# Attention on VectorE: the reciprocal of a unit's row sums behind the mask and maximum of the next unit

## The chip, the cores and the metric

One core of a Trainium2 chip. The metric is the time of one launch in device microseconds (us). TensorE (PE, with its weight loads as PEld), VectorE (DVE), ScalarE (ACT), GpSimd (POOL) and SyncE (SP, which issues DMAs) run their own instruction streams in order, and wait for each other through semaphores.

## What is computed

Four layers, each added to its input: attention, a mixture of experts, a state space layer, and a soft mixture of experts. The change touches the attention alone (batch 2, 1024 rows, 256 columns, 16 query heads, 4 key heads, head size 128):

```python
q = (x @ Wq.T).reshape(b, s, H, DH)
k = (x @ Wk.T).reshape(b, s, KVH, DH)
v = (x @ Wv.T).reshape(b, s, KVH, DH)
q = q * cos + _rotate_half(q) * sin
k = k * cos + _rotate_half(k) * sin
...
scores = jnp.einsum('bhqd,bhkd->bhqk', q, k) * scale
mask = iq >= ik - WIN
scores = jnp.where(mask[None, None, :, :], scores, jnp.float32(-jnp.inf).astype(scores.dtype))
attn = jax.nn.softmax(scores, axis=-1)
out = jnp.einsum('bhqk,bhkd->bhqd', attn, v)
...
return out @ Wo.T
```

A row may look at all keys before it and at 128 behind it.

## The kernel before, in words

`attention_stage` goes through 8 rounds, one for each pair of a key head and a batch (`ROUNDS = B * KVH`). `by_rounds` writes out rounds 0, 1, 6 and 7, and runs rounds 2 to 5 from a loop with a register. A round has 4 query heads (0 to 3 here) of 8 units each, so 256 units in all. A unit is 128 query rows of one head: unit i of a head reads `keys_of(i)` keys, 256 for unit 0, 128 more for each one after it, and 1024 for units 6 and 7. "Unit (1, 3)" below is unit 3 of head 1 of a round, and "step (1, 3)" is the turn of each engine's loop over `u` with that unit.

What happens to a unit:

- PE: `scores` (L502), three split products for each 512 keys, into one of two PSUM score buffers. It waits until the exponentials of the unit two back have read that buffer.
- DVE: `row_max`, which adds the edge mask to 128 columns (L602, not for unit 7), then takes the row maxima (L604).
- ACT: `exps` (L687), exponentials into one of four buffers `probs`, with the row sums as a second, short instruction.
- DVE: `invert`, the reciprocals of the row sums (L609).
- POOL: `normalize` (L759), which multiplies the unit's probabilities by them.
- PE: `transposes` (L512), 128 columns at a time, into two PSUM banks `tbank`; up to four blocks are a "half". Halves are numbered through a round, and the even ones go to bank 0, the odd ones to bank 1.
- DVE copies the even halves out (L562), ACT the odd ones (L564), in `copy_halves`. The next half in the same bank waits for that copy.
- PE: the product with V (L483), then with Wo (L491), in items set between the units.

The same round also prepares the queries of its next head, and in head 3 the keys and queries of the next round. One such item is a projection on PE (L474), a copy out on ACT (`copy_raw`, L664), a cosine product on DVE (`times_cos`, L574), two sine products on POOL (`times_sin`, L751), their sum on DVE (`add_turned`, L583), a rounding on ACT (`round_turned`, L672), and the rest on DVE (`rest_turned`, L591). The sum comes one step after the cosine product, the rest two steps after it. The items stand at units 1 and 5 of head 0, at units 2 and 4 of heads 1 and 2, and at units 1 to 4 of head 3 (not in round 7).

The order is written out by hand and is the same for each step. In the step of unit u, PE does the scores of u+1, the transposes of u-2, then the items; ACT copies the odd halves of u-2, does the exponentials of u+1, then roundings and copies for the items; POOL normalizes u, then does sine products; and DVE's order is in `one_round` (L621 on): `invert(u)`, `row_max(u+1)`, the copies of u-2, the rests, the sums and the cosine products that fall into the step, and in some steps of head 0 an addition of finished output to x (L618). Heads 1 and 3 have an even half in unit 1, with three blocks, so that step 3 of these two heads has a DVE copy, and in heads 0 and 2 it has none.

Of the kernel before, what the change touches and what calls it, by code (L numbers as in the profile page):

```python
# [49 lines left out]
def wait(eng, sem, count):  # L50

    if not isinstance(count, int) or count > 0:
        eng.wait_ge(sem, count)
# [211 lines left out]
def attention_stage(nc, x_sb, xT, ident, loaded, wqk_d, wo_d, values_d):  # L265
# [9 lines left out]
    def keys_of(i):  # L275
        return min(i + 1 + WIN // P, QT) * P
# [24 lines left out]
    def multiplied(u):  # L301
        h, i = units[u]
        found = []
        if i == LAG:
            found += [("o", 0, h - 1, 1)] if h else last_items[:1]
        if h == 0 and i in (LAG + 1, LAG + 2):
            found += last_items[1:3] if i == LAG + 1 else last_items[3:]
        if i == GT + LAG:
            found.append(("o", 0, h, 0))
        return found  # L310
# [31 lines left out]
    with ExitStack() as ctx:  # L342
# [43 lines left out]
        def splits(it, b, u):  # L386
            return b == B - 1 and units[u] == (HG - 1, 0) and not (isinstance(it, int) and it + 1 == ROUNDS)

        def unit_after(it, b, u):
            if u + 1 < NU:  # L390
                return it, b, u + 1
            return None if isinstance(it, int) and it + 1 == ROUNDS else (it + 1, 1 - b, 0)

        def unit_before(it, b, u):
            if u >= LAG:
                return it, b, u - LAG
            return None if isinstance(it, int) and it == 0 else (it - 1, 1 - b, u - LAG + NU)
# [6 lines left out]
        def ropes(it, u):  # L404
            return [x for x in projected(u) if x[0] in "kq" and not not_there(it, x)] if u >= 0 else []

        with nc.Block() as block:
# [139 lines left out]
            def copy_halves(eng, it, u, which):  # L547

                h, i = units[u]
                g = i // GT  # L550
                for q, (v, j0, j1) in enumerate(halves):
                    if v == u and q % 2 == which:
                        wait(eng, half_done, it * NHALF + q + 1)

                        if h > 0:
                            wait(eng, item_done, place_of_product(it, h - 1, g) + 1)
                        elif not (isinstance(it, int) and it == 0):
                            wait(eng, item_done, place_of_product(it - 1, HG - 1, g) + 1)
                        dst = pT[g][:, j0:j1, (i % GT) * P:(i % GT + 1) * P]
                        src = tbank[which][:, 0:(j1 - j0) * P].rearrange("p (j c) -> p j c", c=P)  # L560
                        if which == 0:
                            nc.vector.tensor_copy(dst, src).then_inc(half_copied[0], 1)  # L562
                        else:
                            nc.scalar.activation(dst, src, ACT.Copy).then_inc(half_copied[1], 1)  # L564

            @block.vector
            def _(dve):
                def times_cos(it, x):
                    kind, d, h, c = x
                    r = rope_number(it + d, kind, h, c)  # L570
                    i = rope_number(0, kind, h, c) % 2
                    table = 0 if kind == "k" else 2
                    wait(dve, raw_copied, r + 1)
                    nc.vector.tensor_tensor(rc[i][:, :], raw[i][:, :],  # L574
                                            rope[:, table, c * BANK:(c + 1) * BANK], ALU.mult).then_inc(cos_done, 1)

                def add_turned(it, x):
                    kind, d, h, c = x
                    r = rope_number(it + d, kind, h, c)
                    i = rope_number(0, kind, h, c) % 2  # L580
                    wait(dve, cos_done, r + 1)
                    wait(dve, sin_done, r * 2 + 2)
                    nc.vector.tensor_tensor(rc[i][:, :], rc[i][:, :], rs[i][:, :], ALU.add).then_inc(turned, 1)  # L583

                def rest_turned(it, b, x):
                    kind, d, h, c = x
                    r = rope_number(it + d, kind, h, c)
                    i = rope_number(0, kind, h, c) % 2
                    hi, lo = turned_parts(b, x)
                    wait(dve, rounded, r + 1)  # L590
                    nc.vector.tensor_tensor(lo, rc[i][:, :], hi, ALU.subtract).then_inc(rope_done, 1)  # L591

                def split_weights(owner):
                    wait(dve, w_rounded, owner + B)
                    nc.vector.tensor_tensor(w[1][:, :, :], w_in[:, :, :], w[0][:, :, :], ALU.subtract).then_inc(w_split, B)

                def row_max(it, b, u):
                    h, i = units[u]
                    wait(dve, score_done, it * NU + u + 1)
                    if i + 1 < QT:  # L600
                        edge = score[u % 2][:, (i + 1) * P:(i + 2) * P]
                        nc.vector.tensor_tensor(edge, edge, mask[:, :], ALU.add).then_inc(masked, 1)  # L602
                        wait(dve, masked, it * NMASK + h * (QT - 1) + i + 1)
                    nc.vector.tensor_reduce(nmax[:, u % NP:u % NP + 1], score[u % 2][:, 0:keys_of(i)], AX.X, ALU.max,  # L604
                                            negate=True).then_inc(max_done, 1)

                def invert(it, u):
                    wait(dve, exp_done, it * NU + u + 1)
                    nc.vector.reciprocal(rinv[:, u % NP:u % NP + 1], rsum[:, u % NP:u % NP + 1]).then_inc(rinv_done, 1)  # L609
# [11 lines left out]
                def one_round(it, b):  # L621
                    for u in range(NU):
                        after, before = unit_after(it, b, u), unit_before(it, b, u)
                        invert(it, u)
                        if after:
                            row_max(*after)
                        if before:
                            copy_halves(dve, before[0], before[2], 0)
                        for x in ropes(it, u - 2):
                            rest_turned(it, b, x)  # L630
                        for x in ropes(it, u - 1):
                            add_turned(it, x)
                        for x in ropes(it, u):
                            times_cos(it, x)
                        if splits(it, b, u):
                            split_weights(it + 1)
                        for x in multiplied(u):
                            if x[0] == "w":
                                add_output(it, b, x)
# [2103 lines left out]
```

## Time and profile before

| what | us |
|---|---|
| median of three runs | 3274.86 (3269.99 to 3281.89) |
| the profiled execution | 3278.96 |
| its span, first to last instruction | 3277.2 |
| the attention's units, about | 57 to 1121 |
| PE busy over the span | 2771.2 (85%) |
| DVE busy over the span | 2198.1 (67%) |
| ACT busy over the span | 1649.6 (50%) |
| POOL busy over the span | 1357.0 (41%) |

The profiled execution lies 4.1 us above the median of the runs, and 1.8 us of its time lie outside the span. Shares over the whole span mix four layers; what the change is worth must be read between 57 and 1121 us. A group of instructions by line gives the busy time, the mean of one instruction, and the idle time of its engine just ahead, with what ended it. In the timeline a row gives start, duration, engine, line, operation and tiles, how many instructions were put together, and in brackets the idle time ahead with its releaser. Where rows of one engine overlap by some hundredths, the engine took in the next instruction before the last one had ended.

### The profile page before, as it was taken

How to read it: one execution, taken by the hardware profiler on the slowest of the kernel's cores; microseconds unless marked ns; L12 is line 12 of the kernel's file. 1: busy time of each engine (PE TensorE's matmuls, PEld its weight loads, DVE VectorE, ACT ScalarE, POOL GpSimd, SP SyncE). 2: the span in 40 equal slices, each digit the busy share in tenths (PEclk: the TensorE clock that was granted, in tenths of full speed). 3: DMA queues.
4: the chain of work that ended last, by engine and by line, in shares of the span. 5: the costliest groups of instructions: out<-in, count | busy, mean ns of one | idle time of the engine just before them, and what ended most of it. 6: DMA issues, size and time to landing. Idle time of an engine off the chain costs nothing. (4 is left out here: it accounts for less than half of the span.)

```text
span 3277.2 us, 49982 instructions
## 1 busy us (share of the span) xinstructions
PE 2771.2 (85%) x16112; PEld 2198.5 (67%) x16112; DVE 2198.1 (67%) x3777; ACT 1649.6 (50%) x3284; POOL 1357.0 (41%) x1263
## 2 busy tenths in 40 slices
PE   6988998999989719992469999999999982889798
PEld 5666766666667518992358888888888871556598
DVE  5666556556675426674669999999999958333354
ACT  4444434444343304440348777777787851344443
POOL 3655556556464230003026666666666652000100
PEclk9999999999999859996679999999999995899899
DMA  4000000000000033221223333333333321223222
GB/s 146 1 7 7 15 8 1 23 7 1 13 1 1 26 136 113 89 94 59 73 90 104 119 111 108 117 104 117 118 100 121 99 84 40 65 65 88 79 104 89
DMA packets 168558, 224.70 MB, mean 69 GB/s; under 512 B 12384, under 2 KB 137312, under 8 KB 163424
## 3 DMA queue, kind: packets, MB, share of 16 engines
q1 hardware_dynamic: 165216, 213.02, 19.7%
q0 software_dynamic: 3072, 8.39, 0.8%
q8 instruction: 131, 2.15, 0.3%
q14 instruction: 139, 1.14, 0.1%
HBM read 178.38 MB, written 42.99 MB: 68 GB/s over the span
## 5 line engine op out<-in xcount | busy, mean ns | idle before, releaser
L759 POOL TENSOR_TENSOR attn_probs<-attn_probs,attn_rinv 128x1024 f32<-128x1024 f32 (+6 forms) x256 | 355.8, 1397 | 311.4 <-DVE attn_rinv L609 302.2
L687 ACT ACTIVATE attn_probs<-attn_score,attn_nmax 128x1024 f32<-128x1024 f32 (+6 forms) x256 | 213.7, 835 | 239.8 <-DVE attn_nmax L604 233.4
L502 PE MATMUL attn_score<-attn_kT,attn_qT 128*128 128x512 f32 (+3 forms) x1248 | 309.5, 377 | 16.8 <-ACT attn_probs L687 14.2
L483 PE MATMUL attn_bank<-attn_pT,attn_V 128*128 128x512 f32 (+3 forms) x832 | 317.6, 533 | 0.9 <-ACT attn_pT L564 0.9
L751 POOL TENSOR_TENSOR attn_rs<-attn_raw,attn_in_rope 64x512 f32<-64x512 f32 x160 | 239.0, 1494 | 190.1 <-ACT attn_raw L664 183.8
L1826 ACT ACTIVATE ssm_decay<-ssm_decay,ssm_tab 128x128 f32<-128x128 f32 x1024 | 312.2, 392 | 0.0
L512 PE MATMUL attn_tbank<-main_ident,attn_probs 128*128 128x128 f32 x1376 | 204.8, 282 | 84.0 <-DVE attn_pT L562 66.6
L483 PEld LDWEIGHTS attn_bank<-attn_pT,attn_V 128*128 128x128 f32 x832 | 159.5, 196 | 151.4 <-issue 130.7
L502 PEld LDWEIGHTS attn_score<-attn_kT,attn_qT 128*128 128x128 f32 x1248 | 217.5, 191 | 55.0 <-issue 12.7
L1743 PE MATMUL ssm_ybank<-ssm_wout,ssm_yg 128*128 128x256 f32 x1024 | 245.4, 383 | 2.5 <-issue 2.5
L512 PEld LDWEIGHTS attn_tbank<-main_ident,attn_probs 128*128 128x128 f32 x1376 | 160.2, 144 | 122.9 <-issue 53.5
L1698 PE MATMUL ssm_gbank<-mamba_xT,ssm_wg 128*128 128x256 f32 x1536 | 234.6, 301 | 8.5 <-DVE ssm_gate L1900 8.5
L1885 DVE SCALAR_TENSOR_TENSOR ssm_cv<-ssm_xbank,mamba_conv,ssm_cv 128x1021 f32<-128x1021 f32 x183 | 233.0, 1273 | 10.8 <-ACT ssm_cv L1800 10.1
L604 DVE TENSOR_REDUCE attn_nmax<-attn_score 128x1 f32<-128x1024 f32 (+6 forms) x256 | 223.1, 871 | 7.9
L1698 PEld LDWEIGHTS ssm_gbank<-mamba_xT,ssm_wg 128*128 128x128 f32 x1536 | 196.6, 190 | 38.9 <-issue 38.8
L1743 PEld LDWEIGHTS ssm_ybank<-ssm_wout,ssm_yg 128*128 128x128 f32 x1024 | 188.1, 192 | 26.0 <-issue 4.1
L1686 PE MATMUL ssm_xbank<-mamba_xT,ssm_wx 128*128 128x512 f32 x732 | 185.1, 402 | 0.0
L2022 POOL TENSOR_TENSOR ssm_scaled<-ssm_state,ssm_tab 128x512 f32<-128x512 f32 x96 | 107.3, 1118 | 157.5 <-DVE ssm_state L1939 115.2
L2026 POOL TENSOR_TENSOR ssm_tmp<-ssm_sq 128x256 f32<-128x256 f32 x128 | 139.9, 1093 | 74.2 <-ACT ssm_sq L1835 74.2
L564 ACT ACTIVATE attn_pT<-attn_tbank 128x512 f32<-128x512 f32 (+3 forms) x208 | 108.3, 521 | 120.4 <-PE attn_tbank L512 120.4
L1920 DVE SCALAR_TENSOR_TENSOR ssm_dbanks<-ssm_xct,ssm_skip,ssm_dbanks 128x128 f32<-128x128 f32 x512 | 144.1, 349 | 32.6 <-PE ssm_dbanks L1728 31.2
L602 DVE TENSOR_TENSOR attn_score<-attn_score,attn_in_mask 128x128 f32<-128x128 f32 x224 | 64.6, 289 | 150.7 <-PE attn_score L502 150.7
(283 smaller groups left out, 6198.6 us busy)
## 6 DMA issues: line engine op xcount, KB each, us to landing
ssm_decay<-sums_rows SPq DMA_DIRECT2D x128, 512.0 KB, 3.7
ssm_eacb<-decay_rows SPq DMA_DIRECT2D x224, 128.0 KB, 3.0
ffn_w_in<-moe_w_dram SPq DMA_DIRECT2D x16, 1024.0 KB, 5.9
logit_rows<-soft_logits SPq DMA_DIRECT2D x32, 512.0 KB, 3.2
comb_logits<-logit_rows SPq DMA_DIRECT2D x16, 1024.0 KB, 4.8
moe_in<-disp_zeros SPq DMA_DIRECT2D x4, 1280.0 KB, 8.5
ffn_rows<-moe_in SPq DMA_DIRECT2D x8, 640.0 KB, 7.0
moe_out<-ffn_result SPq DMA_DIRECT2D x8, 640.0 KB, 6.5
```

Of the source, the lines that this page charges most:

```text
L483: last = nc.tensor.matmul(out[:, q0:], V[b][:, j, :], pT[c][:, j, q0:], start=(j == 0), stop=(j == nb - 1))
L502: last = nc.tensor.matmul(score[u % 2][:, c0:c1], qp[:, i * P:(i + 1) * P], kp[:, c0:c1], start=(n == 0), stop=(n == 2))
L512: last = nc.tensor.transpose(tbank[q % 2][:, (j - j0) * P:(j - j0 + 1) * P], probs[u % NP][:, j * P:(j + 1) * P], ident[:, :])
L604: nc.vector.tensor_reduce(nmax[:, u % NP:u % NP + 1], score[u % 2][:, 0:keys_of(i)], AX.X, ALU.max, negate=True).then_inc(max_done, 1)
L687: nc.scalar.activation(probs[u % NP][:, 0:keys_of(i)], score[u % 2][:, 0:keys_of(i)], ACT.Exp, bias=nmax[:, u % NP:u % NP + 1], scale=1.0, ...
L751: nc.gpsimd.tensor_tensor(rs[i][lo:lo + DH // 2, :], raw[i][half, :], rope[half, table, c * BANK:(c + 1) * BANK], ALU.mult).then_inc(sin_d ...
L759: nc.gpsimd.tensor_tensor(row, row, rinv[:, u % NP:u % NP + 1].broadcast_to([P, keys_of(i)]), ALU.mult)\
L1686: last = nc.tensor.matmul(k.bank[:, c * BANK:(c + 1) * BANK], w[:, k.q, d, :], x[:, d, t0:t0 + BANK], start=(n == 0), stop=(n == len(todo) ...
L1698: last = nc.tensor.matmul(gbank[:, c * GB:(c + 1) * GB], w[:, d, q * P:(q + 1) * P], x[:, d, t0:t0 + GB], start=(n == 0), stop=(n == len(t ...
L1743: last = nc.tensor.matmul(ybank[:, k.j * D:(k.j + 1) * D], yg[k.j][:, c, :], wout[k.par][:, c, :], start=(c == 0), stop=(c == GC - 1))
L1826: last = nc.scalar.activation(decay[k.j][:, h, :], decay[k.j][:, h, :], ACT.Relu, scale=-1.0, bias=k.table(0)[:, h:h + 1])
L1885: ins = v.scalar_tensor_tensor(k.cv[:, lag:], k.bank[:, 0:S - lag], k.weight(t), k.cv[:, lag:], ALU.mult, ALU.add)
```

## The change

`one_round` of DVE calls `row_max` of the next unit ahead of `invert` of this unit. Nothing else is changed; no instruction is added or left out, and the waits of each instruction stay its own. In the last step of the last round there is no next unit, so that one reciprocal stays where it was.

```diff
                 def one_round(it, b):
                     for u in range(NU):
                         after, before = unit_after(it, b, u), unit_before(it, b, u)
-                        invert(it, u)
                         if after:
                             row_max(*after)
+                        invert(it, u)
                         if before:
                             copy_halves(dve, before[0], before[2], 0)
                         for x in ropes(it, u - 2):
```

Of the five engines DVE's order alone differs. Steps (1, 3) and (1, 4) of round 0 on DVE before (L609 is `invert`, L602 and L604 are `row_max`, L562 the copy of a half, L583 a sum, L591 a rest):

```order
L609 RECIPROCAL attn_rinv<-attn_rsum 128x1
L602 TENSOR_TENSOR attn_score<-attn_score,attn_in_mask 128x128
L604 TENSOR_REDUCE attn_nmax<-attn_score 128x1
L562 COPY attn_pT<-attn_tbank 128x3x128
L583 TENSOR_TENSOR attn_rc<-attn_rc,attn_rs 128x512
L609 RECIPROCAL attn_rinv<-attn_rsum 128x1
L602 TENSOR_TENSOR attn_score<-attn_score,attn_in_mask 128x128
L604 TENSOR_REDUCE attn_nmax<-attn_score 128x1
L591 TENSOR_TENSOR attn_qT<-attn_rc,attn_qT 128x512
```

And now:

```order
L602 TENSOR_TENSOR attn_score<-attn_score,attn_in_mask 128x128
L604 TENSOR_REDUCE attn_nmax<-attn_score 128x1
L609 RECIPROCAL attn_rinv<-attn_rsum 128x1
L562 COPY attn_pT<-attn_tbank 128x3x128
L583 TENSOR_TENSOR attn_rc<-attn_rc,attn_rs 128x512
L602 TENSOR_TENSOR attn_score<-attn_score,attn_in_mask 128x128
L604 TENSOR_REDUCE attn_nmax<-attn_score 128x1
L609 RECIPROCAL attn_rinv<-attn_rsum 128x1
L591 TENSOR_TENSOR attn_qT<-attn_rc,attn_qT 128x512
```

The reciprocal now stands right ahead of the copy, the sum and the rest, where the maximum stood.

Step (1, 6) of round 0 and the start of step (1, 7) on DVE before:

```order
L609 RECIPROCAL attn_rinv<-attn_rsum 128x1
L604 TENSOR_REDUCE attn_nmax<-attn_score 128x1
L562 COPY attn_pT<-attn_tbank 128x4x128
L591 TENSOR_TENSOR attn_qT<-attn_rc,attn_qT 128x512
L609 RECIPROCAL attn_rinv<-attn_rsum 128x1
L602 TENSOR_TENSOR attn_score<-attn_score,attn_in_mask 128x128
L604 TENSOR_REDUCE attn_nmax<-attn_score 128x1
```

And now:

```order
L604 TENSOR_REDUCE attn_nmax<-attn_score 128x1
L609 RECIPROCAL attn_rinv<-attn_rsum 128x1
L562 COPY attn_pT<-attn_tbank 128x4x128
L591 TENSOR_TENSOR attn_qT<-attn_rc,attn_qT 128x512
L602 TENSOR_TENSOR attn_score<-attn_score,attn_in_mask 128x128
L604 TENSOR_REDUCE attn_nmax<-attn_score 128x1
L609 RECIPROCAL attn_rinv<-attn_rsum 128x1
```

Between the reciprocal and the rest there is now one copy instead of a maximum and a copy.

## Rows read from the trace of the kernel before

**Rows 1.** Three stretches: us, PE, PEld, DVE, ACT, POOL busy, PEclk, DMA.
```profile
60.00:1110.00 1050.00, 942.82 (x4367) 689.93 (x4366) 645.51 (x1199) 456.62 (x937) 582.44 (x408) 0.98 0.03 8
638.70:642.60 3.90, 3.84 (x17) 2.57 (x18) 3.52 (x6) 2.76 (x6) 3.74 (x3) 1.00 0.00 0
699.90:706.20 6.30, 6.26 (x17) 3.81 (x17) 5.62 (x7) 2.73 (x6) 4.74 (x4) 0.59 0.00 1
```

**Rows 2.** Waits, 60 to 1110 us: who waited for whom, total, times, longest.
```profile
PE attn_tbank L512 <- DVE attn_pT L562: 66.6, 58, 4.8
```

**Rows 3.** VectorE by line, 60 to 1110 us: busy, mean ns, idle before, releasers.
```profile
L583 DVE TENSOR_TENSOR attn_rc<-attn_rc,attn_rs 128x512 f32<-128x512 f32 x76 | 96.5, 1270 | 36.6 <-POOL attn_rs L751 36.6
L602 DVE TENSOR_TENSOR attn_score<-attn_score,attn_in_mask 128x128 f32<-128x128 f32 x222 | 64.1, 289 | 150.7 <-PE attn_score L502 150.7
...
L609 DVE RECIPROCAL attn_rinv<-attn_rsum 128x1 f32<-128x1 f32 x255 | 40.2, 158 | 34.7 <-ACT attn_probs L687 31.7 <-issue 2.2
```

**Rows 4.** Timeline, round 4, head 1, units 3 to 5: start, us, idle before.
```profile
627.38 1.25 POOL L759 TENSOR_TENSOR attn_probs<-attn_probs,attn_rinv 128x640 f32<-128x640 f32 x1 [0.16 <-POOL attn_rs L751]
...
630.56 0.96 DVE L604 TENSOR_REDUCE attn_nmax<-attn_score 128x1 f32<-128x768 f32 x1
...
631.44 0.55 DVE L562 COPY attn_pT<-attn_tbank 128x384 f32<-128x384 f32 x1
...
631.90 0.68 DVE L583 TENSOR_TENSOR attn_rc<-attn_rc,attn_rs 128x512 f32<-128x512 f32 x1
...
632.58 0.16 DVE L609 RECIPROCAL attn_rinv<-attn_rsum 128x1 f32<-128x1 f32 x1
...
632.82 1.47 POOL L759 TENSOR_TENSOR attn_probs<-attn_probs,attn_rinv 128x768 f32<-128x768 f32 x1 [4.19 <-DVE attn_rinv L609]
...
635.89 0.69 DVE L574 TENSOR_TENSOR attn_rc<-attn_raw,attn_in_rope 128x512 f32<-128x512 f32 x1 [1.05 <-ACT attn_raw L664]
...
638.03 0.68 DVE L562 COPY attn_pT<-attn_tbank 128x512 f32<-128x512 f32 x1
...
638.76 0.88 PE L512 MATMUL attn_tbank<-main_ident,attn_probs 128*128 128x128 f32 x6 [1.69 <-DVE attn_pT L562]
```

**Rows 5.** Timeline, round 4, head 3: a VectorE sum beside a GpSimd product.
```profile
693.54 1.72 POOL L759 TENSOR_TENSOR attn_probs<-attn_probs,attn_rinv 128x768 f32<-128x768 f32 x1 [0.16 <-POOL attn_rs L751]
...
693.85 1.95 DVE L583 TENSOR_TENSOR attn_rc<-attn_rc,attn_rs 128x512 f32<-128x512 f32 x1
```

**Rows 6.** Timeline, round 4, head 3, units 3 to 6.
```profile
687.73 0.68 DVE L591 TENSOR_TENSOR attn_kT<-attn_rc,attn_kT 128x512 fp32r<-128x512 f32 x1
...
688.33 0.68 DVE L583 TENSOR_TENSOR attn_rc<-attn_rc,attn_rs 128x512 f32<-128x512 f32 x1
...
699.94 1.54 PE L512 MATMUL attn_tbank<-main_ident,attn_probs 128*128 128x128 f32 x6 [4.39 <-DVE attn_pT L562]
```

**Rows 7.** Timeline, round 6 (written out), heads 1 and 2, step of unit 6.
```profile
907.82 1.20 DVE L604 TENSOR_REDUCE attn_nmax<-attn_score 128x1 f32<-128x1024 f32 x1
907.98 1.89 POOL L759 TENSOR_TENSOR attn_probs<-attn_probs,attn_rinv 128x1024 f32<-128x1024 f32 x1 [0.70 <-DVE attn_rinv L609]
...
909.54 0.88 DVE L591 TENSOR_TENSOR attn_qT<-attn_rc,attn_qT 128x512 fp32r<-128x512 f32 x1
...
911.88 1.07 PE L512 MATMUL attn_tbank<-main_ident,attn_probs 128*128 128x128 f32 x8 [0.64 <-DVE attn_pT L562]
...
937.54 1.15 DVE L591 TENSOR_TENSOR attn_qT<-attn_rc,attn_qT 128x512 fp32r<-128x512 f32 x1
```

**Rows 8.** Timeline, round 4, step (1, 6) and the start of head 2.
```profile
641.49 2.23 DVE L591 TENSOR_TENSOR attn_qT<-attn_rc,attn_qT 128x512 fp32r<-128x512 f32 x1
...
647.42 0.17 DVE L609 RECIPROCAL attn_rinv<-attn_rsum 128x1 f32<-128x1 f32 x1 [0.76 <-ACT attn_probs L687]
...
648.46 0.68 DVE L562 COPY attn_pT<-attn_tbank 128x512 f32<-128x512 f32 x1
...
649.19 0.44 PE L512 MATMUL attn_tbank<-main_ident,attn_probs 128*128 128x128 f32 x2 [0.40 <-DVE attn_pT L562]
```

## The prediction, made before the changed kernel was run

> **What bounds the kernel now.** I read the stretches first. From 60 to 1110 us, the attention's units, PE is busy for 942.82 of 1050 us at a granted clock of 0.98, DVE for 645.51 and POOL for 582.44 [rows 1]. So PE sets the pace there, and what any change can give or take is PE's waiting, about 107 us, or an addition to it. The waits come next: PE's largest is the transposes' wait for DVE's copy out of the bank they want to write, 66.6 us in 58 pieces [rows 2]. Whatever moves these copies moves the end, and a copy stands on DVE behind the maximum of its step and behind the rope work of the step before. Third, DVE by line: its reciprocal waits for the exponentials 31.7 us in all, its mask waits for scores 150.7 us, and the sum L583 is busy 96.5 us with a mean of 1270 ns [rows 3], though one alone takes 0.68 us [rows 4]. The timeline tells why: a sum that begins 0.31 us after a POOL product does not end until 0.54 us behind the product's end (693.54 + 1.72 = 695.26, and 693.85 + 1.95 = 695.80) [rows 5]. Sums and rests read two operands from SBUF; copies and masks read PSUM and keep their durations.
>
> **The change, part by part.** Nothing is added or removed. All 255 moved reciprocals go behind a mask and a maximum. I cost three consequences.
>
> *First, the wait for the exponentials no longer stands ahead of the maximum.* At the start of head 2 the reciprocal waits 0.76 us, the maximum and the copy follow, and PE waits 0.40 us for that copy [rows 8]. With the scores already there, the maximum starts ahead of that wait and the copy is out some 0.5 us sooner, so PE's wait goes: 0.40 in each of 8 rounds, 3.2 us. The rest of the 31.7 us is (31.7 - 8 x 0.76) / 8 = 3.2 us a round. Most of it lies where DVE has time before its copy is wanted; of this I take a tenth, 0.3 us a round, 2.4 us. The gain is 5.6 us; its bounds are 0 and 31.7 us [rows 3]. What is late next there is PE's own work.
>
> *Second, POOL now starts its product right when DVE comes to a sum or a rest.* POOL begins 0.08 us after a reciprocal has ended (632.58 + 0.16, then 632.82) [rows 4]. Before, the maximum stood between, and POOL was through or well on its way by the time of the rope work. In heads 1 and 3 step 3 has a copy ahead of the rope work, which is just long enough to let POOL go first. Head 1: the maximum ends at 630.56 + 0.96 = 631.52; before, the product of unit 3 had run long before, from 627.38 for 1.25 us. Now the reciprocal takes the copy's place at 631.44, POOL runs from 631.68 to 632.93, the copy starts 0.09 us later than it did (631.53), and the sum would start at 631.99, inside the product. By the measured hold it ends at 632.93 + 0.54 = 633.47 instead of 632.58: 0.89 us late. The next reciprocal no longer stands behind it, which gives back the 0.09, so the next mask is 0.8 us late. Queued behind it are the next maximum, ACT's exponentials, ACT's copy of the projection, the cosine product at 635.89 and the copy at 638.03, on which PE already waits 1.69 us [rows 4]: this is on the path, 8 x 0.8 = 6.4 us. Head 3 has the same step with a rest and a sum, 687.73 and 688.33 [rows 6]; the rest is held first and the sum follows, 0.89 us late. ACT's rounding, its copy of the next projection and the cosine product wait for that sum, up to the copy for which PE waits 4.39 us [rows 6]. That is in 7 rounds, as round 7 prepares nothing: 6.2 us. Together 12.6 us. The bounds: 0, if something else covers the late sum, and 15 times the longest hold in the rows, 2.23 - 0.68 = 1.55 [rows 8], or 23 us. I stay with the worked 0.8 and 0.89, since the product's width is known at both places. Where step 3 has no copy, in heads 0 and 2, the sum or rest starts 0.15 us ahead of POOL and goes free: nothing.
>
> The Trainium skill (SBUF — State Buffer, section "Who interferes with whom") says that a DVE instruction with two SBUF inputs and a GpSimd instruction that reads SBUF exclude each other for a whole instruction, by order of start. By it the held one would run its full 0.68 us behind the product, 0.14 more than the rows have, and the sum below would be about 3 us higher; it speaks against this change.
>
> *Third, the rest in step 6 of the written-out rounds 0, 1, 6 and 7.* In head 1 POOL starts at 907.98 beside the maximum of 1.20 us and the rest waits for its end, to 910.42 [rows 7]. Now the maximum comes first, from about 907.74 to 908.94, POOL starts at about 909.10 and ends at 910.99, and the rest at 911.53: 1.1 us late, 1.0 without the reciprocal behind it. The next maximum and copy follow, and PE waits for that copy 0.64 us already [rows 7]: 4 x 1.0 = 4.0 us. In head 2 the rest at 937.54 [rows 7] is late by as much, but I know no DVE wait of PE behind it and take 0.7: 4 x 0.7 = 2.8 us. Bounds: 0 and 8 x 1.1 = 9. In the loop's rounds POOL has two products queued there and the rest is held for 2.23 us in any case [rows 8]: nothing new.
>
> The sum is 12.6 + 6.8 - 5.6 = 13.8 us. POOL's later start I otherwise cost at nothing: a product has two steps until its transposes. Where the mask waits for scores the product moves by several us (627.38 to 631.68 in the case above), and if that cover is too short PE waits for POOL instead. On the profiled execution the sum is 3278.96 + 13.8 = 3292.8; the median of the runs is 4.1 below it, so I forecast 3274.86 + 13.8 = 3289 us. With its terms at three quarters or one and a half their size the likeliest case spans about 3281 to 3299. No change means within 0.3%, 9.8 us, about what a measurement of this kernel can tell.
>
> **The rivals.**
>
> *Faster:* the ring of exponentials, reciprocal, maximum and next exponentials paces the small units at each head's start, and freeing it pays nearly everywhere. For it: 31.7 us of waits [rows 3] and the 0.40 in rows 8. Against it: the large waits of PE stand behind cosine products that wait for ACT [rows 4], not behind reciprocals. Freeing half of the 31.7 with the holds covered gives 3259 us, all of it 3243. It decides from where the gain is over three times my 5.6 us, or where POOL turns out to start too late to meet the sums. Chance 0.12.
>
> *No change to be measured:* the late sums are covered, because ACT reaches the next projection late anyway, and half of the second and third parts arrives: 19.4 / 2 - 5.6 = 4 us, 3279 us. For it: ACT and PE both wait there, and one row can't exclude that another path is as late. Against it: PE's wait behind that chain is 1.69 and 4.39 us [rows 4, 6]. Chance 0.26.
>
> *Slower by much more:* the longer waits also lower PE's clock. Behind the wait of 4.39 us the granted clock is 0.59 over 6.3 us, between its levels of 1.2 and 2.4 GHz; behind that of 1.69 us it is 1.00 [rows 1, 4, 6]. The latter becomes 2.5 us and nothing here shows on which side that falls. At 0.59 PE's 6.26 us would have been 3.7 at full clock, so up to 2.6 us a place; in 8 rounds, with half absorbed, 10 us more: 3299 us, at most 3309. The Trainium skill (TensorE: Matmul & The Clock Gate, Part 1) has the array at half clock after little activity, and so counts for this rival. POOL's lateness as a new wait of PE would give as much: some 24 places where the mask waits long, at 0.4 us each. Chance of both 0.18.
>
> That the change doesn't do what it says is out: DVE's order shows every reciprocal but the last behind the maximum.
>
> **How the numbers follow.** The likeliest case has 0.44, the slower one 0.18, both slower by over 0.3%: 0.62. Same 0.26, faster 0.12. The range reaches from 3266, half way into the faster case, to 3308, nearly the end of the slow one, and leaves out about 0.15.
>
> **What would show it.** Right: the reciprocals' wait for exponentials nearly gone, the mask's wait about as before; in step 3 of heads 1 and 3 a sum or rest of about 1.5 us instead of 0.68, ending 0.54 us behind a POOL product; PE's waits of 1.69 and 4.39 us grown by some 0.8; the wait of 0.40 at head 2 gone; L583 and L591 with higher means. Wrong: sums and rests of unchanged length, PE's total idle time in the stretch smaller than before, or large waits of PE for POOL.

## The result, and the profile after

| | before | changed |
|---|---|---|
| median (runs) | 3276.31 us (4: 3269.99 to 3281.89) | 3297.45 us (4: 3294.39 to 3299.14) |
| ratio, 95% interval | | 1.0062 (1.0048 to 1.0076) |
| the profiled execution | 3278.96 | 3299.14 |

The change makes the kernel 21 us slower; the forecast was 3289, the range 3266 to 3308. (It started from 3274.86, the median of three runs of before; a fourth run moved that by 1.45 us.) The profiled executions differ by 20.2 us. To see where they lie, I cut the span at the first scores matmul (L502) and at the end of the attention's last instruction (an addition on L618). Of before (windows: us, then PE, PEld, DVE, ACT, POOL busy, PEclk, DMA share, GB/s):

```profile
56.73:1122.10 1065.37, 955.94 (x4425) 700.82 (x4423) 650.12 (x1208) 459.11 (x942) 582.69 (x408) 0.98 0.03 9
1122.10:3277.20 2155.10, 1777.12 (x11536) 1466.71 (x11536) 1519.80 (x2493) 1167.86 (x2305) 761.97 (x843) 0.91 0.29 95
```

Of the changed kernel, the same view:

```profile
55.30:1139.05 1083.75, 956.81 (x4425) 702.76 (x4423) 691.12 (x1208) 457.18 (x942) 588.06 (x408) 0.97 0.03 9
1139.05:3297.40 2158.35, 1781.24 (x11536) 1469.35 (x11536) 1519.89 (x2493) 1167.47 (x2305) 761.59 (x843) 0.90 0.30 95
```

The length less PE's busy time is **PE's waiting in the attention**: 1065.37 - 955.94 = 109.43 us before, 126.94 changed, 17.5 more. PE's own work grew by 0.9, the attention began 1.4 earlier, and the layers behind it took 3.3 longer: 17.5 + 0.9 - 1.4 + 3.3 = 20.3, the difference within rounding. DVE is busy 41 us more with the same 1208 instructions. By line, DVE from 60 to 1110 us of the changed kernel (as in [rows 3]):

```profile
L583 DVE TENSOR_TENSOR attn_rc<-attn_rc,attn_rs 128x512 f32<-128x512 f32 x76 | 103.2, 1358 | 29.3 <-POOL attn_rs L751 29.3
L591 DVE TENSOR_TENSOR attn_qT<-attn_rc,attn_qT 128x512 fp32r<-128x512 f32 x62 | 85.8, 1385 | 0.0
L602 DVE TENSOR_TENSOR attn_score<-attn_score,attn_in_mask 128x128 f32<-128x128 f32 x221 | 64.8, 293 | 170.1 <-PE attn_score L502 169.6
L574 DVE TENSOR_TENSOR attn_rc<-attn_raw,attn_in_rope 128x512 f32<-128x512 f32 x76 | 62.3, 820 | 87.8 <-ACT attn_raw L664 87.8
L609 DVE RECIPROCAL attn_rinv<-attn_rsum 128x1 f32<-128x1 f32 x254 | 38.7, 152 | 0.0
```

The reciprocal's wait for exponentials, 31.7 us in [rows 3], is gone from the list, and part of it has moved to the mask (150.7 to 169.6). Sums, rests and cosine products, the three forms with two SBUF operands, are longer: the sums by 6.7 us in all, the rests of queries from a mean of 975 ns to 1385, the cosine products from 692 to 820. PE's waits in that stretch (as in [rows 2]):

```profile
PE attn_tbank L512 <- DVE attn_pT L562: 77.7, 46, 4.8
PE attn_score L502 <- ACT attn_probs L687: 24.0, 19, 2.2
PE attn_tbank L512 <- ACT attn_pT L564: 9.8, 8, 2.2
PE attn_bank L474 <- DVE attn_w L595: 5.5, 3, 2.0
PE attn_tbank L512 <- POOL attn_probs L759: 4.9, 12, 0.6
```

The wait for DVE's copies grew by 11.1 us, that of scores for exponentials to 24.0. The wait for POOL's products is 4.9 us in all: POOL does start late, and it costs next to nothing.

**Head 1, step 3** (timeline of the changed kernel, round 4; the place of [rows 4]):

```profile
639.38 0.96 DVE L604 TENSOR_REDUCE attn_nmax<-attn_score 128x1 f32<-128x768 f32 x1
...
640.25 0.15 DVE L609 RECIPROCAL attn_rinv<-attn_rsum 128x1 f32<-128x1 f32 x1
640.32 0.54 DVE L562 COPY attn_pT<-attn_tbank 128x384 f32<-128x384 f32 x1
...
640.48 1.25 POOL L759 TENSOR_TENSOR attn_probs<-attn_probs,attn_rinv 128x640 f32<-128x640 f32 x1 [4.47 <-DVE attn_rinv L609]
...
640.77 1.51 DVE L583 TENSOR_TENSOR attn_rc<-attn_rc,attn_rs 128x512 f32<-128x512 f32 x1
...
642.21 0.28 DVE L602 TENSOR_TENSOR attn_score<-attn_score,attn_in_mask 128x128 f32<-128x128 f32 x1
...
644.93 1.66 PE L502 MATMUL attn_score<-attn_kT,attn_qT 128*128 128x512 f32 x6 [0.63 <-ACT attn_probs L687]
...
648.33 0.87 PE L512 MATMUL attn_tbank<-main_ident,attn_probs 128*128 128x128 f32 x6 [1.74 <-DVE attn_pT L562]
```

Read it as a race: the reciprocal releases POOL at 640.48, the copy keeps DVE until 640.77, and the sum then lies inside the product. It ends at 642.28, 0.55 us behind the product's end at 641.73. The mask and maximum behind it are late, so are ACT's exponentials, and PE's scores of unit 7 wait 0.63 us for these. The wait of 1.69 us in [rows 4] has hardly grown (1.74), since the scores have already waited ahead of it.

**Head 2, steps 3 and 4** (the same view):

```profile
668.65 0.67 DVE L583 TENSOR_TENSOR attn_rc<-attn_rc,attn_rs 128x512 f32<-128x512 f32 x1
...
668.81 1.62 POOL L759 TENSOR_TENSOR attn_probs<-attn_probs,attn_rinv 128x640 f32<-128x640 f32 x1 [4.73 <-DVE attn_rinv L609]
...
670.57 0.15 DVE L609 RECIPROCAL attn_rinv<-attn_rsum 128x1 f32<-128x1 f32 x1
670.64 0.67 DVE L562 COPY attn_pT<-attn_tbank 128x512 f32<-128x512 f32 x1
...
670.80 1.47 POOL L759 TENSOR_TENSOR attn_probs<-attn_probs,attn_rinv 128x768 f32<-128x768 f32 x1 [0.37 <-DVE attn_rinv L609]
671.23 1.59 DVE L591 TENSOR_TENSOR attn_qT<-attn_rc,attn_qT 128x512 fp32r<-128x512 f32 x1
...
672.52 3.13 POOL L751 TENSOR_TENSOR attn_rs<-attn_raw,attn_in_rope 64x512 f32<-64x512 f32 x2 [0.25 <-ACT attn_raw L664]
...
672.74 1.79 DVE L574 TENSOR_TENSOR attn_rc<-attn_raw,attn_in_rope 128x512 f32<-128x512 f32 x1
...
676.31 0.44 PE L512 MATMUL attn_tbank<-main_ident,attn_probs 128*128 128x128 f32 x2 [1.84 <-DVE attn_pT L562]
```

And before, at the same place:

```profile
661.06 1.47 POOL L759 TENSOR_TENSOR attn_probs<-attn_probs,attn_rinv 128x768 f32<-128x768 f32 x1 [4.41 <-DVE attn_rinv L609]
...
662.86 0.68 DVE L591 TENSOR_TENSOR attn_qT<-attn_rc,attn_qT 128x512 fp32r<-128x512 f32 x1
...
664.00 0.69 DVE L574 TENSOR_TENSOR attn_rc<-attn_raw,attn_in_rope 128x512 f32<-128x512 f32 x1 [0.46 <-ACT attn_raw L664]
664.12 3.04 POOL L751 TENSOR_TENSOR attn_rs<-attn_raw,attn_in_rope 64x512 f32<-64x512 f32 x2 [1.60 <-ACT attn_raw L664]
...
666.47 0.44 PE L512 MATMUL attn_tbank<-main_ident,attn_probs 128*128 128x128 f32 x2 [0.85 <-DVE attn_pT L562]
```

Step 3 has no copy: the sum starts 0.16 us ahead of POOL and takes 0.67, and it is POOL's product that is longer (1.62, against 1.25 in head 1). Step 4 has a copy: the rest is held to 1.59 us, and because it ends late, the cosine product comes 0.22 us behind the sine instead of 0.12 ahead of it and is held as well, 1.79 instead of 0.69. PE's wait grows from 0.85 to 1.84 us, in all 8 rounds. The prediction does not have this place.

**Head 1, step 6 of round 6** (the place of [rows 7]):

```profile
924.34 1.89 POOL L759 TENSOR_TENSOR attn_probs<-attn_probs,attn_rinv 128x1024 f32<-128x1024 f32 x1 [1.83 <-DVE attn_rinv L609]
924.77 2.01 DVE L591 TENSOR_TENSOR attn_qT<-attn_rc,attn_qT 128x512 fp32r<-128x512 f32 x1
...
928.25 1.06 PE L512 MATMUL attn_tbank<-main_ident,attn_probs 128*128 128x128 f32 x8 [1.78 <-DVE attn_pT L562]
```

The rest takes 2.01 us instead of 0.88 and ends 0.55 behind the product; PE's wait is 1.78 instead of 0.64. But of the written-out rounds only round 6 looks like this. In rounds 0, 1 and 7 the rest takes 2.01 us as well, and PE's wait is 0.51, 0.50 and 0.49, less than before. PE in round 1, and in round 6 for comparison:

```profile
240.09 0.85 PE L512 MATMUL attn_tbank<-main_ident,attn_probs 128*128 128x128 f32 x6 [1.92 <-DVE attn_pT L562]
240.77 4.88 PE L483 MATMUL attn_bank<-attn_pT,attn_V 128*128 128x512 f32 x10
...
247.79 1.06 PE L512 MATMUL attn_tbank<-main_ident,attn_probs 128*128 128x128 f32 x8 [0.50 <-DVE attn_pT L562]
```

```profile
920.56 0.85 PE L512 MATMUL attn_tbank<-main_ident,attn_probs 128*128 128x128 f32 x6 [1.92 <-DVE attn_pT L562]
921.24 3.18 PE L483 MATMUL attn_bank<-attn_pT,attn_V 128*128 128x512 f32 x10
```

The two products with V, as windows:

```profile
240.77:245.65 4.88, 4.88 (x14) 2.53 (x13) 4.88 (x5) 2.10 (x4) 3.05 (x2) 0.65 0.00 0
921.24:924.42 3.18, 3.18 (x14) 1.91 (x13) 3.18 (x4) 1.10 (x3) 1.35 (x2) 1.00 0.02 5
```

In both rounds PE has waited 0.66 us for exponentials and 1.92 for a copy. In round 1 the product with V then takes 4.88 us at a granted clock of 0.65, between its levels of 1.2 and 2.4 GHz; in round 6 it takes 3.18 at 1.00. A PE that is late itself waits less for the late copy. Why round 6 kept its clock is not shown.

### The profile page after: what moved, and what is told of

It reads as the page before. It is cut to its first block and busy times, and to the rows that moved or that the text cites. A ratio compares the mean times of both kernels' runs of the same rounds, so it can differ in the third digit from the quotient of the medians.

```text
span 3297.4 us, 49982 instructions
## 1 busy us (share of the span) xinstructions
PE 2774.6 (84%) x16112; PEld 2202.0 (67%) x16112; DVE 2239.2 (68%) x3777; ACT 1647.3 (50%) x3284; POOL 1362.0 (41%) x1263
## 5 line engine op out<-in xcount | busy, mean ns | idle before, releaser
L759 POOL TENSOR_TENSOR attn_probs<-attn_probs,attn_rinv 128x1024 f32<-128x1024 f32 (+6 forms) x256 | 364.8, 1431 | 397.0 <-DVE attn_rinv L609 391.5
L502 PE MATMUL attn_score<-attn_kT,attn_qT 128*128 128x512 f32 (+3 forms) x1248 | 309.8, 378 | 25.5 <-ACT attn_probs L687 25.2
L502 PEld LDWEIGHTS attn_score<-attn_kT,attn_qT 128*128 128x128 f32 x1248 | 217.9, 191 | 63.1 <-ACT attn_probs L687 15.0
L604 DVE TENSOR_REDUCE attn_nmax<-attn_score 128x1 f32<-128x1024 f32 (+6 forms) x256 | 223.5, 873 | 7.7
L602 DVE TENSOR_TENSOR attn_score<-attn_score,attn_in_mask 128x128 f32<-128x128 f32 x224 | 65.6, 293 | 171.3 <-PE attn_score L502 170.7
L1920 DVE SCALAR_TENSOR_TENSOR ssm_dbanks<-ssm_xct,ssm_skip,ssm_dbanks 128x128 f32<-128x128 f32 x512 | 144.2, 350 | 36.6 <-PE ssm_dbanks L1728 35.2
```

The source lines that it names most:

```text
L502: last = nc.tensor.matmul(score[u % 2][:, c0:c1], qp[:, i * P:(i + 1) * P], kp[:, c0:c1], start=(n == 0), stop=(n == 2))
L759: nc.gpsimd.tensor_tensor(row, row, rinv[:, u % NP:u % NP + 1].broadcast_to([P, keys_of(i)]), ALU.mult)\
```

## The experiments

Three theories stood at first. **A**, the prediction's: sums and rests are held by POOL where the reciprocal releases POOL while a copy occupies DVE. **B**: the reciprocals' lateness costs by itself, through POOL. **C**: the ring of exponentials, reciprocal and maximum paces the small units, and freeing it pays more than A says. `first` is true in the steps that keep the order of before:

```diff
+                        first = u % QT > 2 or bool(ropes(it, u - 1) or ropes(it, u - 2))
+                        if first:
+                            invert(it, u)
                         if after:
                             row_max(*after)
-                        invert(it, u)
+                        if not first:
+                            invert(it, u)
```

The measured numbers of each kernel are in this table: length and busy time come from a window over each kernel's attention as above, "waiting" is their difference, and "behind" is the span from the attention's end. These four columns are of one profiled execution each; the medians and ratios are of all runs. Beside e1 to e4 the median of before was 3278.23 us (16 runs), beside e5 to e8 3277.30 (22), beside e9 to e11 3275.39 (17).

| kernel | length | PE busy | waiting | behind | median | ratio to before (95%) |
|---|---|---|---|---|---|---|
| before | 1065.37 | 955.94 | 109.4 | 2155.1 | 3276.31 | |
| changed | 1083.75 | 956.81 | 126.9 | 2158.4 | 3297.45 | 1.0062 (1.0048 to 1.0076) |
| e1_small_units | 1060.27 | 957.29 | 103.0 | 2146.3 | 3265.36 | 0.9967 (0.9954 to 0.9981) |
| e2_not_at_rope | 1059.53 | 956.48 | 103.1 | 2156.2 | 3262.06 | 0.9945 (0.9931 to 0.9958) |
| e3_not_at_step3 | 1070.89 | 953.82 | 117.1 | 2159.5 | 3284.09 | 1.0020 (1.0011 to 1.0029) |
| e4_invert_last | 1053.94 | 950.54 | 103.4 | 2147.9 | 3261.04 | 0.9947 (0.9933 to 0.9960) |
| e5_not_at_2_4 | 1083.00 | 964.04 | 119.0 | 2152.9 | 3293.31 | 1.0050 (1.0037 to 1.0063) |
| e6_not_at_five | 1059.00 | 953.46 | 105.5 | 2147.1 | 3271.29 | 0.9983 (0.9973 to 0.9993) |
| e7_only_step3 | 1072.62 | 951.52 | 121.1 | 2154.0 | 3285.08 | 1.0026 (1.0017 to 1.0035) |
| e8_behind_cosine | 1105.09 | 959.29 | 145.8 | 2152.7 | 3317.22 | 1.0127 (1.0113 to 1.0142) |
| e9_not_at_step6 | 1077.28 | 958.17 | 119.1 | 2155.2 | 3289.68 | 1.0041 (1.0027 to 1.0054) |
| e10_best | 1050.59 | 951.52 | 99.1 | 2152.5 | 3262.23 | 0.9962 (0.9949 to 0.9974) |
| e11_only_2_4 | 1066.87 | 954.23 | 112.6 | 2154.8 | 3278.53 | 1.0010 (1.0001 to 1.0019) |

Where the waiting lies is told by a second table. It puts PE's waiting, from the same executions, to the step of PE's loop in which it falls, and adds up the eight rounds. A loss from step 3 of heads 1 and 3 shows in (1, 6) and (3, 6), one from step 4 of head 2 in (2, 6), one from step 6 of heads 1 and 2 in (2, 0) and (3, 0); (2, 2) is the wait of 0.40 us in [rows 8]. What an edit leaves alone repeats well: from (2, 0) to (3, 0) e7 and before agree within 0.1 us.

| kernel | (1, 6) | (2, 0) | (2, 2) | (2, 6) | (2, 7) | (3, 0) | (3, 6) | all others |
|---|---|---|---|---|---|---|---|---|
| before | 13.6 | 5.7 | 3.6 | 6.5 | 1.9 | 2.8 | 40.9 | 34.4 |
| changed | 19.8 | 6.4 | 0.0 | 14.7 | 0.0 | 4.0 | 46.4 | 35.5 |
| e1_small_units | 13.7 | 5.8 | 0.0 | 6.6 | 1.9 | 2.8 | 40.9 | 31.4 |
| e3_not_at_step3 | 14.3 | 10.3 | 0.1 | 14.8 | 0.0 | 3.0 | 40.3 | 34.4 |
| e7_only_step3 | 19.2 | 5.7 | 3.6 | 6.5 | 1.9 | 2.8 | 46.7 | 34.7 |
| e5_not_at_2_4 | 19.7 | 5.1 | 0.1 | 6.6 | 1.9 | 5.9 | 46.2 | 33.5 |
| e11_only_2_4 | 13.6 | 5.8 | 3.6 | 14.3 | 0.0 | 1.0 | 40.8 | 33.7 |
| e9_not_at_step6 | 19.7 | 4.4 | 0.0 | 14.7 | 0.0 | 1.4 | 44.7 | 34.1 |
| e6_not_at_five | 14.3 | 5.8 | 0.1 | 6.5 | 1.9 | 2.7 | 40.2 | 34.0 |

**The gain alone.** e1 moves the reciprocal only in steps of units 0 to 2 without a sum or rest (the diff above); e2 in every step without a sum or rest (`first = bool(ropes(it, u - 1) or ropes(it, u - 2))`).

> Maximum ahead of the reciprocal only in steps of units 0 to 2 that have no sum and no rest (ten of a round's 32 steps); the old order in all others. Theory A (the loss comes from sums and rests that are held by a POOL product which the reciprocal now releases right ahead of them; the gain is the exponentials' wait): 3 to 6 us below the kernel before, PE's wait of 0.40 us at head 2's start gone, no sum or rest longer than before. Rival B (the loss comes from POOL's later products, for which PE waits): within 2 us of before, as the products of these units are late too. Rival C (the ring of exponentials, reciprocal and maximum paces the small units): 10 to 16 us below.

> Maximum ahead of the reciprocal in every step but those with a sum or a rest. Theory A: 3 to 8 us below the kernel before, sums and rests as long as before (L583 and L591 means about 1.27 and 1.0 us). Rival B: 0 to 6 us above before, since about half of the late products stay late.

Both are faster, and by more than A said: 13 and 16 us by the medians, where A had 3 to 6 and 3 to 8. By its time e1 lies in C's range. But PE's waiting fell by 6.4 and 6.3 us, where the prediction had 5.6: by the waiting, nearly all of the gain lies in the small units and has A's size, and C is not needed for it. The rest of e1's time lies behind the attention (2146.3 us against 2155.1), in code that is the same; more on that below. For e2 the rest isn't shown: its profiled execution, 3273.42 us, is the slowest of its five runs.

**Step 3 of heads 1 and 3.** e3 keeps the order of before there alone (`first = u in (QT + 3, 3 * QT + 3)`); e7 is the reverse, the kernel before with only these two steps changed (`first = u not in (...)`).

> The changed order in every step but (1, 3) and (3, 3), which keep the reciprocal first. Theory A: about 12 us below the changed kernel (8 to 14), so 7 to 12 us above the one before; the sum of step (1, 3) takes 0.68 us again. Rival B: as the changed kernel, 20 us above before, because two steps of 32 change little of POOL's lateness.

> The order of before everywhere but in step 3 of heads 1 and 3, where the maximum goes first. Theory A (the held sums and rests of these two steps cost by themselves what the prediction has, 6.4 and 6.2 us): 12 us above before, 3288 to 3292, the sums' mean at 1.35 us as in the changed kernel, and no change elsewhere. Rival (they cost only together with the other moved steps, since PE waits at another place anyway): 0 to 5 us above before.

e3 takes 9.9 us of waiting away and is 13.4 us below the changed kernel; e7 adds 11.7 us of waiting and the sums have their mean of 1360 ns, but the time rises by 7.8 only; in the profiled execution PE's work took 4.4 us less. By step, (1, 6) and (3, 6) together rise by 11.4 us in e7 and fall by 11.6 in e3: by the waiting A's 12.6 is confirmed from both sides. By the time e7 lies between A and its rival. In e3 (2, 0) grows by 3.9 us, which is why its waiting falls by 9.9 only: without the hold of step 3, PE's product with V takes 3.18 us in round 1 again, and the wait of 1.78 us behind step 6 of head 1 stands in all four written-out rounds.

**Hold or lateness.** e4 puts the reciprocal even later, behind the copies, rests and sums, ahead of the cosine products; e8 behind these too.

```diff
                         if after:
                             row_max(*after)
-                        invert(it, u)
                         if before:
                             copy_halves(dve, before[0], before[2], 0)
                         for x in ropes(it, u - 2):
                             rest_turned(it, b, x)
                         for x in ropes(it, u - 1):
                             add_turned(it, x)
+                        invert(it, u)
                         for x in ropes(it, u):
                             times_cos(it, x)
```

> The reciprocal still later in each step: behind the maximum, the copy, the rests and the sums, ahead of the cosine products. Theory A: no sum or rest starts behind a fresh product, so most of the loss goes although POOL starts later than in the changed kernel: 5 us below to 5 us above the kernel before. Rival B: slower than the changed kernel, over 21 us above before, with PE's waits for POOL grown.

> The reciprocal behind maximum, copy, rests, sums and also the cosine product, which waits 1.0 to 2.0 us for ACT's copy of the projection. Theory A (only the holds cost, and POOL's lateness is covered): all sums, rests and cosine products at 0.68 to 0.7 us, which saves 8 x 1.0 us in step 4 of head 2 against the kernel with the reciprocal ahead of the cosine product: 3251 to 3259 us. Rival (a product that starts 2 to 3 us later makes PE wait for POOL): PE's transposes wait for POOL's products 10 us or more beyond the 4.4 of before, and the time is 3265 to 3285 us. I lean to between: 3258 to 3265.

In e4 every sum runs free (DVE by line, 60 to 1110 us), the waiting is 23.5 us below the changed kernel's, and it beats the kernel before by 17 us:

```profile
L574 DVE TENSOR_TENSOR attn_rc<-attn_raw,attn_in_rope 128x512 f32<-128x512 f32 x76 | 66.8, 879 | 89.3 <-ACT attn_raw L664 89.3
...
L583 DVE TENSOR_TENSOR attn_rc<-attn_rc,attn_rs 128x512 f32<-128x512 f32 x76 | 52.2, 687 | 38.1 <-POOL attn_rs L751 38.1
```

And of PE's waits in the same stretch:

```profile
PE attn_tbank L512 <- POOL attn_probs L759: 26.2, 40, 1.0
```

So B is not what makes the change slow. POOL's lateness exists all the same: PE's waits for POOL's products are 26.2 us in e4 where the changed kernel has 4.9, as B expected, but other waits fall by more. A's range, 5 us below to 5 above before, was missed too. By the waiting e4 is 6.0 us below before; in the profiled execution PE's work took 5.4 us less and the stretch behind the attention 7.2. What lateness can cost e8 shows, the slowest of all. Its sums and cosine products are at 688 and 692 ns, but (DVE by line, then PE's waits, 60 to 1110 us)

```profile
L583 DVE TENSOR_TENSOR attn_rc<-attn_rc,attn_rs 128x512 f32<-128x512 f32 x76 | 52.3, 688 | 135.1 <-POOL attn_rs L751 135.1
```

```profile
PE attn_tbank L512 <- POOL attn_probs L759: 74.9, 67, 3.1
PE attn_tbank L512 <- DVE attn_pT L562: 48.6, 16, 5.2
```

the reciprocal now waits for ACT's copy of the projection through the cosine product ahead of it, POOL's product and the sines queued behind it start late, and PE waits for POOL 74.9 us instead of 4.4. My expectation of 3258 to 3265 was wrong by over 50 us, and the rival, which had the kind of wait right, by over 30: I had priced POOL's lateness as covered, and forgot that POOL's queue carries the sines behind the product, for which the next sums wait (135.1 us instead of 36.6).

**Step 4 of head 2.** e5 is the changed kernel with the order of before there (`first = u == 2 * QT + 4`); e11 is the kernel before with that step alone changed.

> The changed order everywhere but in step 4 of head 2, which has the reciprocal ahead of the maximum again. Theory A (a rest behind a copy is held there, the cosine product behind it by the sine, and the copy that PE waits for comes late in all 8 rounds): the rest back from 1.59 to 0.68 us, the cosine product from 1.79 to 0.69, PE's wait in that step from 1.84 to about 0.8 us, 8 x 1.0 = 8 us, of which step 6 of the written-out rounds may take back up to 4: 4 to 8 us below the changed kernel, 3289 to 3293. Rival (the lateness there is covered further down, as PE waits again two units on): within 2 us of the changed kernel, 3295 to 3299.

> The order of before everywhere but in step 4 of head 2, where the maximum goes first. Theory (the held rest and the cosine product held by the sine behind it make one copy late by 1.0 us in all 8 rounds, by themselves): PE's waiting in the attention 8 us above the 109.4 of before, about 117, and the time 4 to 12 us above before, 3281 to 3289, as PE's clock lets it through. Rival (it costs only behind a head 1 that has been delayed): 0 to 2 us more.

e5 takes 8.0 us of waiting away, as expected, but PE's work took 7.2 us longer in its profiled execution (granted clock 0.96 instead of 0.97), and the median lies only 4.1 below the changed kernel's. e11's wait behind that step goes from 0.85 to 1.78 us in the loop's rounds and from 0.78 to 1.78 in the written-out ones, yet the waiting rises by 3.2 only, and the time by 3.1. The second table tells why. At (2, 6) the two experiments agree: 7.8 us more in e11 than before, 8.1 more in the changed kernel than in e5. In the written-out rounds PE then waits less at the next places: (2, 7) and (3, 0) together fall by 3.7 and 3.8 us. So the place costs about 4 us net in both; the rest of e5's 8.0 lies in other steps, 1.3 of it at (2, 0). The late copy is there in all 8 rounds, as the theories had it, and in the written-out half of them so is the cover of e5's rival.

**Step 6 of heads 1 and 2, and all five.** e9 undoes `u in (QT + 6, 2 * QT + 6)`, e6 these two with the three places above.

> The changed order everywhere but in step 6 of heads 1 and 2, which has the reciprocal first. Measured by PE's waiting in the attention (its length less PE's busy time: 109.4 us before, 126.9 changed). As the prediction had it, its third part comes back: 6.8 us less, about 120, and a time near 3290 us. Rival (in the changed kernel the held work of steps 3 and 4 has already made the copies of these heads late, so the rests of step 6 are covered): 0 to 2 us less, 125 to 127, a time of 3294 to 3300 us.

> The changed order everywhere but in five steps of each round, which have the reciprocal first: step 3 of heads 1 and 3, step 4 of head 2, step 6 of heads 1 and 2. Theory A (these five places carry the whole loss, and what is left is the gain): as fast as the kernel that spares every step with a sum or a rest, 3259 to 3268 us, with the attention's end at 1115 to 1119 us (1122.1 before, 1139.1 changed). Rival (other steps with a sum or a rest lose as well, those without a copy or in head 0): 3270 to 3285 us.

e9 takes 7.8 us of waiting away, and its median is 7.8 below the changed kernel's. That is the size of the third part's 6.8, but not at its places. At (2, 0), behind step 6 of head 1, the waiting falls by 2.0 us, 1.5 of it in round 6 alone. At (3, 0), behind step 6 of head 2, the four written-out rounds give nothing (0.06 us each, 0.00 in the changed kernel), and the loop's rounds, where the prediction had nothing, give 2.9. Another 1.7 lie at (3, 6) and go with PE's clock: in rounds 2 and 4 of e9 the scores ahead of that wait take 2.5 us at 0.54, where the changed kernel has 1.7 at 1.00. So at the places of the third part the rival's 0 to 2 us is the better account. What covers the rests of head 1 is PE's late product with V, which in e9 takes 4.88 us in round 1 as well.

e6 takes away 21.4 of waiting and leaves 3.9 less than before: five of the 32 steps carry nearly all of the loss (e2, which spares every step with a sum or a rest, leaves 6.3 less). The single ones add up to 9.9 + 8.0 + 7.8 = 25.7, so they overlap by 4.3; the 3.9 us that e3 loses at (2, 0) are of this kind. The attention's end, 1114.6 us, is as A had it, but the time, 6 us below before, lies in the rival's range; the profiled execution, 3263.50, is the fastest of twelve.

**The best version.** e10 is e4 with the order of before in step 4 of head 2, where e4 still holds the cosine product.

> Maximum, copy, rests, sums, then the reciprocal, then the cosine product, everywhere but in step 4 of head 2, which has the order of before. Theory (holds and PE's waits add): the cosine product there, 1.71 us behind the reciprocal, goes back to 0.69, PE's wait behind it from 1.29 to about 0.8, 8 x 0.5 = 4 us less waiting than the 103.4 us of the kernel without the exception, and 3254 to 3260 us. Rival (the next wait two units on takes it up): no gain, 3259 to 3264 us.

The waiting falls by 4.3 to 99.1 us, the least of all and as the theory had it, and the time does not, as its rival had it: 3262.23, where e4 had 3261.04; the ratios to before overlap. Both beat the kernel before; between them, and e2, these runs don't decide.

**Behind the attention.** The same stretch in e1 (window as above, to be laid beside the second rows of before and changed):

```profile
1117.05:3263.30 2146.25, 1764.67 (x11536) 1456.92 (x11536) 1520.11 (x2493) 1167.53 (x2305) 761.92 (x843) 0.91 0.30 96
```

The instructions are the same 11536 matmuls, DVE's busy time agrees to 0.4 us, and PE's is 12.5 us shorter than before. Over the kernels the stretch takes 2146 to 2160 us, longer where PE is busy longer (1765 to 1783 us), while DVE's busy time stays at 1520. Runs of one kernel differ by as much: those of before beside e5 to e8 go from 3269.22 to 3284.23. That is why I compare waiting first and medians second. How much of these differences belongs to a kernel and how much to an execution is open: no run here was made for it. Waiting has a weakness of its own: at a lower clock PE's work takes longer and its waits shrink, as in round 1 above, so a fall in waiting counts only beside PE's busy time.

## Why the prediction was right, and where not

- *First part, a gain of 5.6 us:* the mechanism and the size hold, 6.4 by waiting in e1. The wait of 0.40 us at head 2 is gone, 3.5 us at (2, 2) where I had 3.2. The mask's wait, which I expected to stay, grew by 18.9 us.
- *Second part, 12.6 us in step 3 of heads 1 and 3:* 11.4 at (1, 6) and (3, 6) when added alone, 11.6 when undone. The hold is as worked out, 0.55 us behind the product's end where [rows 5] have 0.54. By the rule of the Trainium skill (SBUF — State Buffer, "SBUF: two separate sides") the sum would have run its whole 0.68 us after it; the trace says 0.55, so nothing here supports the 3 us that the rule would have added. Where I looked for the loss was wrong: the waits of 1.69 and 4.39 us stayed (1.74 and 4.44), and PE's scores wait for exponentials instead, 0.63 us where they had not waited in head 1, and 2.01 instead of 1.20 in head 3.
- *"Where step 3 has no copy, in heads 0 and 2 ... nothing":* right for step 3. **This is where the step was missed.** What the paragraph says of a copy ahead of rope work holds for every step, and I applied it to step 3 alone; step 4 of head 2 has a copy ahead of a rest too. Its cost was taken as nothing, and it is 8.1 us at (2, 6) in the changed kernel (7.8 alone), of which the next waits take back 3.8 (3.7). By the timeline most of it is the cosine product's doing, which falls behind the sine.
- *Third part, 6.8 us:* the hold of head 1's rest is as worked out, 2.01 us in all four rounds; its cost is not. **This step failed too.** In rounds 0, 1 and 7 PE's wait is 0.50 us where I had 0.64 + 1.0, as PE is late itself through its clock; with step 3 undone (e3) all four rounds have 1.78. In head 2 the rest is not held in the written-out rounds: in round 1 it starts 0.05 us ahead of the product and takes 0.68. "In the loop's rounds: nothing new" failed for head 2: PE's wait is 1.0 us there and 0.28 in e9 (0.15 before), 4 x 0.7 = 2.9 us. That e9's total of 7.8 is near 6.8 is luck.
- *POOL's lateness at nothing:* right here (4.9 us of waits against 4.4), and not far from its edge: 26.2 in e4, 74.9 in e8.
- *The sum:* 13.8 predicted, 17.5 measured in waiting, 21.1 by the medians. That it came so near is in part luck, since the third part's places gave less than I had and the missed step and the loop's rounds of head 2 more. The 3.3 us behind the attention were no term of the sum.
- *The rivals.* "Faster" fell: the gain by waiting is not over three times 5.6. "No change" fell with e3 and e7: the late sums are not covered. "Slower by much more" through PE's clock: PE's work in the attention is the same in sum (956.8 us against 955.9), so it is not what made the change slow. The mechanism itself is there. In head 1 of round 1 PE is busy 28.27 us at 0.90, where before it was 26.36 at 0.94; other heads give it back.

## What to carry to other kernels

An instruction that releases another engine is also a starting gun: before moving it, go through every step and see which of the two engines gets to the shared SBUF first, not only in the step where you found the race. Here a reciprocal right ahead of a copy lost (the product starts 0.16 us into the copy), right ahead of the two-operand work it won, and behind the sums it won as well; behind an instruction that itself waits, it lost most. Measure a reordering by the waiting of the bounding engine in its stretch as well as by the time: here the rest of the program, unchanged, differed by up to 13 us. Look at the waiting place by place and in every round: a total of the expected size (e9) came from other places than expected, and one round out of four looked like the prediction.

## What the runs showed of the hardware

- The hold is one-sided by who comes first, and a small lead is enough. A sum 0.16 us ahead of POOL's product takes 0.67 us and the product 1.62 instead of 1.25; one 0.29 us behind takes 1.51 and the product 1.25. A rest 0.05 us ahead (head 2, step 6 of round 1) takes 0.68, and the product 2.38 instead of 1.89.
- It is the same for sums, rests and cosine products, against products and sines, and a held one ended 0.55 us behind the product's end at three places (642.28, 672.82 and 926.78 us), whatever its own wait. Of the 121 in the changed kernel's attention that began inside a product or a sine, 113 ended 0.54 or 0.55 us behind its end, the others 0.58 to 0.62. Copies out of PSUM beside a product kept their 0.54 and 0.67 us.
- Behind the same two waits (0.66 and 1.92 us) PE's product with V took 4.88 us at a granted clock of 0.65 in round 1 and 3.18 at 1.00 in round 6.
